# Differential attention taken in halves of heads from PSUM, its roots as logarithm and exponential on ScalarE, with table sets loaded by hand

**Profiler page.** The page is one execution under the profiler, slowest core; times in us unless marked ns, Lnnn a source line. Parts: engine busy times, 40 slices in busy tenths (PEclk is TensorE's granted clock), DMA queues, the critical chain, the costliest instruction groups (busy, mean ns, idle before and its releaser), DMA issues. The chain is left out here.

```text
span 4078.9 us, 57909 instructions
## 1 busy us (share of the span) xinstructions
PE 3154.3 (77%) x17655; PEld 2131.8 (52%) x17656; DVE 2397.4 (59%) x3739; ACT 1436.6 (35%) x2459; POOL 1547.7 (38%) x1169
## 2 busy tenths in 40 slices
PE   7589925669848999889704999578788888759999
PEld 3357713347635666666603998234343343345677
DVE  0448863248553677777552443578788888831465
ACT  2224400124302232232222443255556556403344
POOL 0117600047402555555364222056565555610221
PEclk9689957769988666676756999688888888869899
DMA  1000004620020000000152111322122122100000
GB/s 47 12 0 0 0 3 78 96 26 0 11 92 0 0 0 0 0 0 0 52 147 52 49 49 39 110 53 53 47 60 54 50 55 54 30 23 0 6 12 13
DMA packets 239758, 140.19 MB, mean 34 GB/s; under 512 B 169121, under 2 KB 212323, under 8 KB 239664
## 3 DMA queue, kind: packets, MB, share of 16 engines
q1 hardware_dynamic: 226000, 120.84, 12.4%
q0 software_dynamic: 12192, 14.43, 1.2%
q10 hardware_dynamic: 1472, 3.85, 0.3%
HBM read 103.54 MB, written 35.44 MB: 34 GB/s over the span
## 5 line engine op out<-in xcount | busy, mean ns | idle before, releaser
L2117 POOL TENSOR_TENSOR ssm_dBx<-ssm_du,ssm_bc_wide 128x1488 f32<-128x1488 f32 x128 | 427.0, 3341 | 198.3 <-DVE ssm_state L2422 197.0
L2422 DVE TENSOR_TENSOR_SCAN ssm_state<-ssm_dA,ssm_dBx 128x372 f32<-128x372 f32 x512 | 434.2, 909 | 104.9 <-ACT ssm_dA L2211 84.4
L2296 PE MATMUL ssm_y<-ssm_hC,top_ident 128*128 128x512 f32 (+1 forms) x768 | 406.2, 672 | 94.5 <-DVE ssm_hC L2427 87.3
L2211 ACT ACTIVATE ssm_dA<-ssm_delta,ssm_decay 128x368 f32<-128x368 f32 x512 | 276.6, 564 | 190.4 <-DVE ssm_state L2422 178.7
L554 PE MATMUL dattn_outputs<-dattn_v,dattn_probs 93*93 (+1 forms) x2048 | 278.0, 311 | 58.1 <-DVE dattn_diff L1463 58.1
L2296 PEld LDWEIGHTS ssm_y<-ssm_hC,top_ident 128*128 128x128 f32 x768 | 157.8, 216 | 309.4 <-issue 166.7
L554 PEld LDWEIGHTS dattn_outputs<-dattn_v,dattn_probs 93*93 93x93 f32 x2048 | 265.2, 226 | 62.9 <-issue 61.8
L492 POOL TENSOR_TENSOR dattn_soft<-dattn_soft,dattn_negmax 93x744 f32<-93x744 f32 x128 | 185.7, 1451 | 270.1 <-DVE dattn_negmax L659 270.1
L615 ACT ACTIVATE dattn_probs<-dattn_probsT 93x744 f32<-93x744 f32 x128 | 100.6, 786 | 457.5 <-PE dattn_probsT L538 457.3
L2427 DVE TENSOR_TENSOR ssm_hC<-ssm_state,ssm_c_wide 128x1488 f32<-128x1488 f32 x128 | 218.0, 1703 | 5.1
L482 POOL TENSOR_TENSOR eattn_k<-eattn_k_all,eattn_only 128x372 f32<-128x372 f32 x64 | 51.6, 807 | 373.2 <-ACT eattn_k_all L762 189.1
(11 more groups left out here) (511 smaller groups left out, 7380.0 us busy)
## 6 DMA issues: line engine op xcount, KB each, us to landing
ssm_bc_wide<-bc_rows SPq DMA_DIRECT2D x128, 372.0 KB, 4.2
route_stage<-in_L_ffn_W SPq DMA_DIRECT2D x32, 512.0 KB, 4.0
qkv_rows<-rattn_rows SPq DMA_DIRECT2D x32, 288.0 KB, 3.0
rattn_heads<-qkv_rows SPq DMA_DIRECT2D x96, 96.0 KB, 3.4
moe_sent<-top_blank SPq DMA_DIRECT2D x1, 8060.0 KB, 27.0
tiles_x_in<-moe_sent SPq DMA_DIRECT2D x31, 260.0 KB, 2.7
ssm_state<-moe_back SPq DMA_DIRECT2D x32, 160.0 KB
tok_frames<-in_frames ACTq DMA_DIRECT2D x8, 376.0 KB, 8.5
```

Source lines behind the costliest of these rows:

```text
L2117: pool.tensor_tensor(dBx[:, k % 2, :, :], du[:, :, :], bc_wide[:, q % BUFS, 0, k % 2, :].unsqueeze(1).broadcast_to([P, CC, GT]), ALU.mult) ...
L2211: act.activation(by_utterance(dA[:, ring(k, c), 0:GT])[:, :, 1:], by_utterance(delta[:, c, :])[:, :, 1:], ACT.Exp, scale=decay[:, c, k:k + ...
L2296: mm = pe.matmul(ps_y[:, at], ident[:, :], hC[:, k % 2, :, :].rearrange("p c t -> p (c t)")[:, at], start=(k == 0), stop=(k == N - 1), ski ...
L2422: dve.tensor_tensor_scan(state[:, k % 2, c, :], dA[:, ring(k, c), 0:GT], dBx[:, k % 2, c, :], 0.0, ALU.mult, ALU.add).then_inc(scanned, 1)
```

**Starting point.**

| what | value |
|---|---|
| median of 3 runs (lowest, highest) | 4079.24 us (4073.59, 4084.03) |
| the profiled execution's own time | 4080.59 us |
| its span, with the mean granted clock of TensorE | 4078.9 us, 0.82 |
| busy: TensorE, its weight loads, VectorE, ScalarE, GpSimd | 77%, 52%, 59%, 35%, 38% |
| products with the values in the differential attention | 1312.7 to 1987.0 us |
| the same in the gated attention (16 maps) | 285.8 to 512.1 us |
| ScalarE's table loads in the state space layer, lines 2189, 2195, 2197 and 2211 | 8 at each, 1283 ns each |

**Computes.**

```python
att = softmax(where(causal, q @ k^T / sqrt(hd), -inf))          # 32 maps of 93x93
lambda_full = exp(sum(lambda_q1 * lambda_k1)) - exp(sum(lambda_q2 * lambda_k2)) + LAMBDA_INIT
att = att.reshape(B, H, 2, T, T)
att = att[:, :, 0] - lambda_full * att[:, :, 1]
out = att @ v                                                   # 16 heads of 16 channels
rms = rsqrt(mean(out * out, axis=-1, keepdims=True) + 1e-5)
out = (1.0 - LAMBDA_INIT) * out * rms * gamma
return out.reshape(B, T, C) @ w_proj
```

**Modification.** The maps of a head now stand side by side in one bank, so that a bank holds eight whole heads (a half), and each half is released by itself. VectorE works on the halves through a loop of its own. It takes the reciprocals of the sums, the first product goes to SBUF, the second product with the factor minus lambda is written back to PSUM, and so is the difference. ScalarE squares the difference from PSUM and takes the root as the exponential of -1/2 of a logarithm; the small constant is added as a seventeenth column of the mean. GpSimd's power falls away there, and its copies of keys and queries move by one pair. The addition to the hidden states comes one utterance later. ScalarE's table sets are loaded by hand: one set with exponential and logarithm at the start of the kernel and of the state space layer, one set with Gelu in the mixture, and in the state space layer one load for both SiLUs of a group and one back. The other attentions get the same helper functions with their work in the same order.

```diff
@@ -39,6 +39,14 @@
 MASKED = -1.0e30
 WIDE = 5
 ROUND = 1.5 * 2.0 ** 23
+
+
+EXP_LN, SILU, GELU = 6, 18, 10
+
+
+def load_functions(act, which):
+
+    act.add_instruction(mybir.InstLoadActFuncSet(name=act.bass.get_next_instruction_name(), act_func_set_id=which))
 
 
...
     def position(self, w, j):
 
         n = 4 * w + j
-        return (n, 0) if self.banks_o == 1 else (n // 2, n % 2)
+        return n % HEADS, n // HEADS
...
-    dve.sem_inc(a.outputs_read, 3 - a.banks_o)
+    dve.sem_inc(a.outputs_read, 2)
...
-    def utterance(b, buf, first, cutting):
+    def utterance(b, buf, cutting):
         for p in range(a.pairs):
             shift(b + 1, 1 - buf, p)
-            if p == 1 and root is not None and not first:
-                root(b - 1)
-            if cutting and p % (a.pairs // DC) == 0:
+            if cutting and (p + 1) % (a.pairs // DC) == 0:
...
     def weigh(b, buf, p):
-        if p == 0:
-            pe.wait_ge(a.outputs_read, b + 1)
+        if p % (HEADS // 8) == 0:
+            pe.wait_ge(a.outputs_read, a.banks_o * b + (p * 8 // HEADS + 1))
...
-def attention_act(act, a, ctx_scale=None, extra=None):
+def attention_act(act, a, ctx_scale=None, extra=None, square=None, root=None):
...
+            if root is not None and not first and p % 2 == 0:
+                root(b - 1, p // 2)
             if p and not last:
                 exponential(b + 1, 1 - buf, p - 1)
+            if square is not None and p == 1 and not first:
+                square(b - 1, 1)
+            if square is not None and p == 3:
+                square(b, 0)
...
+def differential_dve(dve, a, context, mean_square, normalise, add, shared):
+
+
+    def utterance(b, buf, age, last):
+        for p in range(a.pairs):
+            half = p // 2
+            if age >= 1 and p == 1:
+                context(b - 1, 1)
+            if p == 3:
+                context(b, 0)
+            if age >= 2 and p == 2:
+                add(b - 2)
+                measure_dve(dve, shared, b - 2, a.added, b - 1)
+            if age >= 1 and p % 2 == 0:
+                mean_square(b - 1, half)
+            if not last:
+                evacuate_dve(dve, a, b + 1, 1 - buf, p)
+            if age >= 1 and p % 2 == 0:
+                normalise(b - 1, 1 - buf, half)
+
+    for p in range(a.pairs):
+        evacuate_dve(dve, a, 0, 0, p)
+    utterance(0, 0, 0, False)
+    utterance(1, 1, 1, False)
+    with dve.Fori(0, B // 2 - 2) as i:
+        for j in range(2):
+            utterance(2 * i + j + 2, j, 2, False)
+    utterance(B - 2, 0, 2, False)
+    utterance(B - 1, 1, 2, True)
+    mean_square(B - 1, 0)
+    normalise(B - 1, 1, 0)
+    context(B - 1, 1)
+    add(B - 2)
+    measure_dve(dve, shared, B - 2, a.added, B - 1)
+    mean_square(B - 1, 1)
+    normalise(B - 1, 1, 1)
+    add(B - 1)
...
-        diff = s.sb("diff", [P, 2, D])
-        square = s.sb("square", [P, 3, HEADS])
-        w_loaded, lam_summed, lam_exp, gamma_ready, ms_ready, rms_ready = (
-            s.sem(k) for k in ("w_loaded", "lam_summed", "lam_exp", "gamma_ready", "ms_ready", "rms_ready"))
+        first = s.sb("first", [P, P])
...
+        def outputs_of(half):
+            of = a.ps_o[0:T, half, 0:HEADS * (HD + 1)].rearrange("p (h m e) -> p m h e", h=HEADS // 2, m=2)
+            return of[:, 0, :, 0:HD], of[:, 1, :, 0:HD], a.ps_o[0:T, half, 0:HEADS * (HD + 1)].rearrange(
+                "p (n e) -> p n e", n=HEADS)[:, :, HD]
...
-                def root(b):
-                    pool.wait_ge(ms_ready, b + 1)
-                    pool.tensor_tensor(square[0:T, 2, :], square[0:T, 1, :], minus_half[0:T, 0:HEADS],
-                                       ALU.pow).then_inc(rms_ready, 1)
-
-                attention_pool(pool, a, root)
+                attention_pool(pool, a)
...
+                def square_of(b, half):
+                    act.wait_ge(differed, 2 * b + (half + 1))
+                    act.wait_ge(ms_ready, 2 * b + half)
+                    act.activation(square[0:T, :, 0:HD], outputs_of(half)[1], ACT.Square,
+                                   scale=1.0 / math.sqrt(HD)).then_inc(squared, 1)
+
+                def root_of(b, half):
+                    n = 2 * b + (half + 1)
+                    act.wait_ge(ms_ready, n)
+                    act.activation(root[0:T, 1, :], root[0:T, 0, :], ACT.Ln).then_inc(logged, 1)
+                    act.wait_ge(logged, n)
+                    act.wait_ge(a.outputs_read, n + 1)
+                    act.activation(root[0:T, 2, :], root[0:T, 1, :], ACT.Exp, scale=-0.5).then_inc(rms_ready, 1)
+
+                attention_act(act, a, ctx_scale=gamma[:, 1:2], square=square_of, root=root_of)
 
...
+                steps.link(dve.memset(square[0:T, :, HD:HD + 1], EPS))
...
-                steps = GroupSteps(dve, a.step, 5, 6)
-                d0, d1 = (diff[0:T, k, :].rearrange("p (h e) -> p h e", h=HEADS) for k in range(2))
-                wide = lambda x: x.unsqueeze(2).broadcast_to([T, HEADS, HD])
-
-                def context(b, buf):
-                    first, second = (a.ps_o[0:T, k, 0:HEADS * (HD + 1)].rearrange("p (h e) -> p h e", h=HEADS)
-                                     for k in range(2))
-                    dve.reciprocal(a.rden[0:T, 0, :], first[:, :, HD])
-                    steps.link(dve.reciprocal(a.rden[0:T, 1, :], second[:, :, HD]))
-                    steps.link(dve.tensor_scalar(a.rden[0:T, 1, :], a.rden[0:T, 1, :], minus_lambda, None, ALU.mult))
-                    dve.tensor_tensor(d0, first[:, :, 0:HD], wide(a.rden[0:T, 0, :]), ALU.mult)
-                    dve.tensor_tensor(d1, second[:, :, 0:HD], wide(a.rden[0:T, 1, :]), ALU.mult).then_inc(a.outputs_read, 1)
-
-                def difference(b, buf):
-                    dve.wait_ge(a.outputs_read, b + 2)
-                    steps.link(dve.tensor_tensor(d0, d0, d1, ALU.add))
-                    steps.link(dve.tensor_tensor(d1, d0, d0, ALU.mult))
-                    steps.link(dve.tensor_reduce(square[0:T, 0, :], d1, AX.X, ALU.add))
-                    steps.link(dve.tensor_scalar(square[0:T, 1, :], square[0:T, 0, :], 1.0 / HD, EPS, ALU.mult, ALU.add))
-                    dve.sem_inc(ms_ready, 1)
-
-                contexts = (context, difference)
-
-                def finish(b, buf):
-                    dve.wait_ge(rms_ready, b + 1)
-                    dve.tensor_tensor(a.ctx[0:T, buf, :].rearrange("p (h e) -> p h e", h=HEADS), d0,
-                                      wide(square[0:T, 2, :]), ALU.mult).then_inc(a.ctx_ready, 1)
+                rden = a.rden[0:T, :].rearrange("p (h m) -> p m h", m=2)
+                wide = lambda x: x.unsqueeze(2).broadcast_to([T, HEADS // 2, HD])
+
+                def context(b, half):
+                    n = 2 * b + (half + 1)
+                    first_out, second_out, sums = outputs_of(half)
+                    dve.wait_ge(a.weighed, 2 + a.pairs * b + (2 * half + 2))
+                    dve.reciprocal(a.rden[0:T, :], sums).then_inc(inverted, 1)
+                    dve.wait_ge(inverted, n)
+                    dve.tensor_tensor(first[0:T, :].rearrange("p (h e) -> p h e", h=HEADS // 2), first_out, wide(rden[:, 0, :]),
+                                      ALU.mult).then_inc(weighted, 1)
+                    dve.scalar_tensor_tensor(second_out, second_out, minus_lambda, wide(rden[:, 1, :]), ALU.mult,
+                                             ALU.mult).then_inc(weighted, 1)
+                    dve.wait_ge(weighted, 2 * n)
+                    dve.tensor_tensor(second_out, second_out, first[0:T, :].rearrange("p (h e) -> p h e", h=HEADS // 2),
+                                      ALU.add).then_inc(differed, 1)
+
+                def mean_square(b, half):
+                    dve.wait_ge(squared, 2 * b + (half + 1))
+                    dve.tensor_reduce(root[0:T, 0, :], square[0:T, :, :], AX.X, ALU.add).then_inc(ms_ready, 1)
+
+                def normalise(b, buf, half):
+                    dve.wait_ge(rms_ready, 2 * b + (half + 1))
+                    dve.tensor_tensor(a.ctx[0:T, buf, half * P:(half + 1) * P].rearrange("p (h e) -> p h e", h=HEADS // 2),
+                                      outputs_of(half)[1], wide(root[0:T, 2, :]), ALU.mult).then_inc(a.outputs_read, 1)
+                    if half:
+                        dve.wait_ge(a.outputs_read, 2 * b + 4)
+                        dve.sem_inc(a.ctx_ready, 1)
 
...
+                differential_dve(dve, a, context, mean_square, normalise, add, shared)
```

More of the change, by code:

```diff
@@ L171, in _ @@
                                       ).then_inc(frames_loaded[part], 16)
+                load_functions(act, EXP_LN)
                 act.wait_ge(cols_loaded, 64)
@@ L381, in __init__ @@
         self.probs = s.sb("probs", [P, 2, 2, GT])
-        self.rden = s.sb("rden", [P, self.banks_o, HEADS])
+        self.rden = s.sb("rden", [P, HEADS])
         self.ctx = s.sb("ctx", [P, 2, D])
@@ L508, in attention_pool @@
                     shift(0, 0, p)
```

(72 more changed lines are left out.)

13 lines of the change are left out of this document (7 added, 6 removed).

**Outcome.** The kernel now needs 6.1% less time.

The changed kernel takes 3826.59 us (median of 4 runs, 3820.85 to 3827.97) beside 4076.41 us for the kernel before on the same chip. The ratio is 0.9391, with a 95% interval from 0.9357 to 0.9425.

What follows compares the result with a forecast made beforehand. The prediction took TensorE at a reduced clock to bound the differential attention loop; going from 22.0 to 13.3 us in each of 32 utterances gives 279 us, of which 255 were taken, for 3825 us, range 3775 to 3905.

Steps and rivals of the forecast that it cites:

- TensorE bounds the loop at a reduced clock: Differential attention loop: TensorE sets the pace at granted clock 0.67; 118 matmuls take 22.0 us an utterance, 13.3 at full rate.
- The wait came largely from one short scaling held up by another engine: TensorE's wait before the products with the values, about 2.1 us an utterance: largely a 93x16 VectorE scaling of 2320 ns.
- The outputs are split into halves, whose chains end about one slot ahead of need: Differential attention outputs: one bank is read while the other is written, so TensorE was expected to run through.
- GpSimd's power goes, and ScalarE has room for the roots: Differential attention: the change removes GpSimd's power, and ScalarE was claimed to have room for squares and roots; no size given.
- The table loads count as nothing: ScalarE: the table loads saved by the change were counted as no gain in time.
- VectorE has 13 us of work in an utterance at most: Differential attention: eight passes of 924 ns and some fourteen operations of at most about 0.4 us, against about 15 us before.
- Of the 279 us that the rates give, 255 us go: Differential attention, 32 utterances: TensorE's rates give 279 us saved; 255 taken, for small waits left and the loop's ends.

**Why the prediction was right, and where it was wrong.**

The main cause: in the kernel before, three operations of VectorE in each utterance worked between SBUF operands while GpSimd worked there too, and were held until GpSimd was done. The first of them, a scaling of 93x16, took 2.0 us on average, and 0.23 us where GpSimd ran nothing beside it. TensorE waited behind it for about 2 us in each utterance, and its clock stood at 0.68 on average over the loop. With the scaling folded into a product and an operand of the other two in PSUM, the three take 0.42 to 0.48 us. That alone, with whole banks and with the roots left on GpSimd, brought the kernel from 4078.3 to 3860.7 us; the whole change brought it to 3826.6 us.

- **TensorE bounds the loop at a reduced clock, and at full clock would do it in 13.3 us an utterance instead of 22.0 us.** Right: the 422 us of the loop are 13.2 us for each of 32 utterances, with about the first 40 us still at half clock. Of the 252 us won, 64 us are waits and 188 us are the same matmuls done faster. Once the clock had risen, it fell again in these kernels only where TensorE waited: waits of about 2 us in each utterance went with 0.68 over the loop, waits of 1.5 us (the change with automatic table loads, one run) with 0.68 too, several waits of 0.3 to 0.7 us (halves with the work back in SBUF) with 0.86, and in kernels with one wait of about 0.6 us in an utterance, or none, the middle of the loop ran at 1.00. But the length of the waits does not settle it. With the scaling alone folded away, waits of 1.9 and 0.9 us in each utterance left the clock at 0.86. What sets how long it stays down is open.
- **The wait came largely from one short scaling held up by another engine.** Right: 30 of the 32 scalings ended within 0.1 us after a GpSimd operation. But it was the first of three held operations. With it alone folded away, the wait at the banks vanished, a new one of 1.9 us rose behind the held normalisation, and the kernel took 3972.9 us.
- **The outputs are split into halves, whose chains end about one slot ahead of need, so that TensorE runs through.** This is the step that failed. A slot, a quarter of an utterance, is 3.3 us, and in the middle of the loop the halves came free only 0.4 to 1.0 us ahead of the products that need them; that was enough. Nor was the split needed for most of the gain: whole banks with the work in PSUM took 3860.7 us, 218 of the 250 us. Halves with the work put back in SBUF took 3917.3 us, 161 us of gain; there the half was still released as late as in the change, so halves with an earlier release may be worth more. Beyond PSUM the rest of the change brings 34 us, 21 us of it in the loop, where the last wait, of about 0.6 us in each utterance, goes too. Whether that is due to the halves or to the changed order of VectorE's work was not separated, and the other 13 us are not accounted for.
- **GpSimd's power goes, and ScalarE has room for the roots.** Room it has, but nothing that can be measured came of it. With the power put back on GpSimd, by halves, the kernel took 3818.5 us (ratio 0.9358, 0.933 to 0.9387): the 93x8 power takes 1643 ns and GpSimd has room for two.
- **The table loads count as nothing.** Right for the state space layer, whose length stayed within 1.1 us. In the attention, loading the set by hand is a condition for roots on ScalarE: with automatic loads, four of 1283 ns in an utterance, the same change took 4065.4 us in one run, almost the time before.
- **VectorE has 13 us of work in an utterance at most.** The bound held with room: 340 us over 32 utterances is 10.6 us, since operations on a half took some 0.29 us and not the 0.4 us at most that had been estimated for each.
- **Of the 279 us that the rates give, 255 us go, for small waits left and for the ends of the loop.** The allowance of 24 us came out by luck. The new loop has hardly a wait, and its slow start is made good by a middle that is faster than forecast, 12.9 us an utterance; it took 422 us, close to 32 x 13.3 = 426 us. The old loop took 674 us and not 32 x 22.0 = 704 us, because it was slower in the stretch from which the 22.0 us were read than on average.

The forecast of 3825 us was met because its sum rested on TensorE's rate at full clock and needed only that the waits go. It did not need the right reason for their going.

**What to carry to other kernels.**

When a small VectorE operation takes far longer than a larger one beside it, look at where GpSimd's operations end: if it ends with them, give it an operand in PSUM or fold it into a product, before rebuilding the buffers. Then look for the other operations of the same kind on the chain, for curing one only moves the wait. A wait of about 2 us on TensorE in each turn of a loop is to be priced with the slower matmuls behind it: in the kernel before they cost 188 us, three times the 64 us of waits that went with them. But that factor does not carry over as it stands: with the scaling alone folded away TensorE was idle for 83 us of the loop, and its matmuls took only 64 us more than in the changed kernel.

**What the runs showed of the hardware that was not expected.**

- A held operation of VectorE can wait for two GpSimd operations in a row: a scaling of 93x16, begun under the first, took 2.42 us and ended 0.04 us after the second.
- The clock can stay at 0.50 through long busy stretches: early in the loop of the changed kernel TensorE did 102 matmuls in 20 us without a gap at 0.50. With whole banks and the work in PSUM the same loop ran at 1.00 in its middle although TensorE was idle for 5.6 of 100 us.
- Waits of nearly the same length went with slow stretches of different length: the clock stood at 0.50 for about 14 us at a time in the kernel before, whose waits were of about 2 us, and for about 4 us at a time with the scaling alone folded away, where they were of 1.9 us. With the work on halves back in SBUF, waits of 0.7 us came 18 times in 400 us, and the clock fell seven times in 440 us.
- GpSimd's power went from 2906 ns for 93x16 to 1643 ns for 93x8.
